# The bias of two linear layers: from a TensorE product with ones to a VectorE addition in PSUM

### What is the reference?

```python
def _L2_ffn_ref(x, CB, SCB, bias):
    out = jnp.einsum('bsk,nk->bsn', x, CB)
    out = out * (SCB * (1.0 / 127.0)) + bias
    return out

def _L3_ffn_ref(x, w_freq_real, w_freq_imag, bias):
    w = jax.lax.complex(w_freq_real, w_freq_imag)
    x_freq = jnp.fft.fft(x, axis=-1)
    y_freq = jnp.einsum('bnd,do->bno', x_freq, w)
    y = jnp.real(jnp.fft.ifft(y_freq, axis=-1))
    return y + bias

    ...
    x = x + _layernorm(_L2_ffn_ref(_layernorm(x, axis=-1), L2_ffn_CB, L2_ffn_SCB, L2_ffn_bias), axis=-1)
    ...
    x = x + _layernorm(_L3_ffn_ref(_layernorm(x, axis=-1), L3_ffn_w_freq_real, L3_ffn_w_freq_imag, L3_ffn_bias), axis=-1)
```

### Which lines change?

The row of ones and its products go. The bias is loaded into all 128 partitions, and VectorE adds it to the four tiles of a row in PSUM before it takes their statistics.

```diff
-        bias, ones = sb("bias", [1, DIM]), sb("ones", [1, P])
+        bias = sb("bias", [P, DIM])
...
-            sp.dma_start(bias[:, :], row_of(bias_dram)).then_inc(loaded, 16)
+            sp.dma_start(bias[:, :], row_of(bias_dram).broadcast_to([P, DIM])).then_inc(loaded, 16)
...
-            pool.memset(ones[:, :], 1.0).then_inc(consts, 1)
...
                 for j in range(TPB):
                     for k in range(KC):
-                        pe.matmul(py[:, b % 2, j, :], xT[:, b % 2, k, j * P:(j + 1) * P], w[:, k, :], start=k == 0, stop=False)
-                    last = pe.matmul(py[:, b % 2, j, :], ones[:, :], bias[:, :], start=False, stop=True)
+                        last = pe.matmul(py[:, b % 2, j, :], xT[:, b % 2, k, j * P:(j + 1) * P], w[:, k, :], start=k == 0, stop=k == KC - 1)
                 last.then_inc(y_ready, 1)
...
-            pe.wait_ge(consts, 1)
...
                     dve.wait_ge(y_read, b - 1)
+                chain.link(dve.tensor_tensor(py[:, b % 2, :, :], py[:, b % 2, :, :], bias[:, :].unsqueeze(1).broadcast_to([P, TPB, DIM]), ALU.add))
                 row_stats_of(b + 2, [py[:, b % 2, j, :] for j in range(TPB)] + (tiles_of(b + AHEAD) if b + AHEAD < BATCH else []))
```

More of the change, by code:

```diff
@@ L3374, in linear_layer @@
         py = ctx.enter_context(nc.psum_tensor(f"{name}_py", [P, 2, TPB, DIM], F32))
-        loaded, w_ready, w_acc, consts = sem("loaded"), sem("w_ready"), sem("w_acc"), sem("consts")
+        loaded, w_ready, w_acc = sem("loaded"), sem("w_ready"), sem("w_acc")
         stats_done, xn_ready, turned, xT_ready, y_ready, y_read, added = (sem(n) for n in "stats_done xn_ready turned xT_ready y_ready y_read added".split())
```

### What does the profiler show before the change?

The page is one execution under the profiler, slowest core; times in us unless marked ns, Lnnn a source line. Parts: engine busy times, 40 slices in busy tenths (PEclk is TensorE's granted clock), DMA queues, the critical chain, the costliest instruction groups (busy, mean ns, idle before and its releaser), DMA issues. The chain is left out here.

```text
span 6318.4 us, 67988 instructions
## 1 busy us (share of the span) xinstructions
PE 4405.5 (70%) x19653; PEld 2305.4 (36%) x19852; DVE 4502.8 (71%) x10079; ACT 2937.1 (46%) x5784; POOL 2911.4 (46%) x2104
## 2 busy tenths in 40 slices
PE   4400000798867889888889986399388887688887
PEld 2200000455532333333333332266143433344444
DVE  6699999454166999999999997512676665355554
ACT  3222222113426666666666662344144444387783
POOL 1289898102236888788788875112311110200001
PEclk7655555898878999999999999599598988699997
DMA  1200000001532444444444444323322221243431
GB/s 32 80 0 0 1 0 0 16 0 53 153 101 97 142 139 145 139 149 142 150 143 147 148 142 136 104 80 89 95 71 70 73 65 30 42 75 65 74 51 34
DMA packets 287925, 517.22 MB, mean 82 GB/s; under 512 B 36785, under 2 KB 196978, under 8 KB 287314
## 3 DMA queue, kind: packets, MB, share of 16 engines
q1 hardware_dynamic: 262226, 466.80, 25.4%
q0 software_dynamic: 12288, 33.57, 1.7%
q10 hardware_dynamic: 13056, 12.59, 0.6%
HBM read 428.56 MB, written 84.28 MB: 81 GB/s over the span
## 5 line engine op out<-in xcount | busy, mean ns | idle before, releaser
L1873 POOL TENSOR_TENSOR scans_G<-scans_G,scans_Cs 128x1024 f32<-128x1024 f32 x512 | 1223.3, 2393 | 361.4 <-DVE scans_G L1949 358.1
L1949 DVE TENSOR_TENSOR_SCAN scans_G<-scans_dA,scans_B 128x1024 f32<-128x1024 f32 x512 | 1169.3, 2284 | 57.5 <-ACT scans_dA L1723 5.6
L1571 PE MATMUL scans_py<-scans_G,ident 128*128 128x512 f32 x2048 | 987.7, 605 | 7.5 <-POOL scans_G L1873 4.8
L1723 ACT ACTIVATE scans_dA<-scans_delta,scans_A 128x511 f32<-128x511 f32 x1024 | 669.3, 717 | 254.7 <-DVE scans_G L1949 253.2
L1941 DVE TENSOR_TENSOR scans_B<-scans_B,scans_du 128x1024 f32<-128x1024 f32 x512 | 617.7, 1207 | 4.0 <-PE scans_B L1559 2.3
L1571 PEld LDWEIGHTS scans_py<-scans_G,ident 128*128 128x128 f32 x2048 | 391.3, 193 | 369.9 <-issue 284.2
L1559 PE MATMUL scans_B<-scans_parts,scans_pick 128*128 128x512 bf16 x940 | 292.2, 386 | 228.8 <-DVE scans_G L1949 223.1
L3297 DVE CUSTOM_DVE_ANT_0 causal_prob<-causal_far,causal_pscore 128x384 f32<-128x384 f32 (+3 forms) x512 | 243.5, 485 | 279.1 <-PE causal_pscore L3060 270.2
L480 PE MATMUL scan_pk<-ident,qkv 64*128 64x64 f32 x384 | 51.9, 317 | 542.9 <-ACT scan_kqv L508 509.9
L525 ACT ACTIVATE scan_seen<-scan_states 128x1024 f32<-128x1024 f32 x128 | 131.0, 1024 | 617.6 <-DVE scan_states L637 470.9
L2822 ACT ACTIVATE lsh_prob<-lsh_pscore,lsh_top 128x512 f32<-128x512 f32 x256 | 175.7, 686 | 449.5 <-DVE lsh_top L2901 448.6
(11 more groups left out here) (502 smaller groups left out, 10361.7 us busy)
## 6 DMA issues: line engine op xcount, KB each, us to landing
scans_Cs<-c_rows SPq DMA_DIRECT2D x512, 512.0 KB, 3.7
lsh_stack<-lsh_query_parts SPq DMA_DIRECT2D x256, 128.0 KB, 3.1
causal_stack<-qk_parts SPq DMA_DIRECT2D x256, 128.0 KB, 6.7
lsh_others<-lsh_angles SPq DMA_DIRECT2D x64, 256.0 KB, 4.3
sorted_x<-scan_blank SPq DMA_DIRECT2D x2, 6144.0 KB, 28.9
moe_xs<-sorted_x SPq DMA_DIRECT2D x48, 256.0 KB, 3.2
moe_sorted_y<-moe_ys ACTq DMA_DIRECT2D x48, 256.0 KB, 3.7
qk_parts<-causal_parts SPq DMA_DIRECT2D x24, 512.0 KB, 4.5
```

Of the source, the lines that this page charges most:

```text
L1571: done = pe.matmul(py[:, c % 2, :], core.ident[:, :], G[:, s % REUSE, i, :], start=False, stop=q == NQ - 1 and i == Q - 1)
L1723: done = act.activation(dA[:, s % RING, i, 1:], delta[:, p, c, 1:], ACT.Exp, scale=A[:, side(b), c, Q * q + i:Q * q + i + 1])
L1873: pool.tensor_tensor(G[:, s % REUSE, :, :], G[:, s % REUSE, :, :], Cs[:, s % RING, :, :], ALU.mult).then_inc(hc_ready, 1)
L1949: dve.tensor_tensor_scan(flat(G[:, s % REUSE, :, :]), flat(dA[:, s % RING, :, :]), flat(B[:, s % 2, :, :]), 0.0, ALU.mult, ALU.add).then_i ...
```

### How long did it take before?

| what | value |
|---|---|
| time, median of 3 runs (lowest to highest) | 6318.42 us (6309.97 to 6319.09) |
| time of the profiled execution | 6320.28 us |
| its span | 6318.4 us |
| mean granted TensorE clock | 0.842 |
| TensorE / VectorE busy over the whole span | 4405.5 us (70%) / 4502.8 us (71%) |
| stage `l2f`, first product to last start of one | 5366.0 to 5449.9 us |
| stage `l3f`, first product with `xT` to last start of one | 6216.2 to 6304.4 us |
| VectorE waiting for products in `l2f` / `l3f` | 45.9 us / 47.9 us |

### What did the forecast say?

TensorE was taken to limit the two linear stages, then a loop through PSUM buffers, VectorE and ScalarE; 2 x (14 - 2.5) = 23 us less than 6318 gave 6295 us, range 6276 to 6311.

### Faster or slower?

Change in run time: -0.54%.

| | before | after |
|---|---|---|
| time, median of 6 runs (lowest to highest) | 6316.88 us (6309.97 to 6319.16) | 6281.73 us (6270.94 to 6290.98) |
| ratio of after to before, 95% interval | | 0.9946 (0.9933 to 0.9959) |
| profiled execution: time, span | 6320.28, 6318.4 us | 6281.71, 6279.9 us |
| stage `l2f`: first product to last finishing activation, starts | 5366.0 to 5456.2: 90.2 us | 5364.5 to 5437.5: 73.0 us |
| stage `l3f`: the same | 6216.2 to 6310.9: 94.7 us | 6200.4 to 6272.4: 72.0 us |

The change saves 35 us by the medians. Between the two profiled executions it is 38.6 us, and the two stages alone account for 17.2 + 22.7 = 39.9 us; the rest of the kernel differs by 1 us.

The account below looks back on a forecast made before the run.

Parts of the forecast that it names:

- TensorE is the limit of the two stages: Both linear stages, about 90 us each: TensorE busy 10.00 of 10 us in most stretches, VectorE's statistics waiting 47.9 us in the last.
- What is removed from TensorE: Per batch row, products with ones: 4 x 0.62 us at full clock, 4 x 1.15 at half, thus 2.5 to 4.6 us.
- what is left: Per batch row, the product after the change: 4 x 1.06 = 4.3 us at full clock, 8.0 at half.
- Both clocks mixed as now: Linear stages: full and half clock stay mixed as before the change, giving 9.1 us a row.
- A loop through VectorE and ScalarE takes over: PSUM buffer's return through product, VectorE, ScalarE: 16.2 or 19.9 us for two rows, 8.1 or 10.0 us a row.
- Eight rows at that pace: Each linear stage: eight rows at 9.1 us instead of 10.9 save 8 x 1.8 = 14 us.
- The addition costs 1.25 us a row and 2.5 us at start and tail: VectorE's 128x1024 addition in PSUM takes about 1.25 us a row; start and tail each pay one, some 2.5 us a stage.
- Slower through a clock that stays at half: Both stages: TensorE waits every row, clock stays at half, a row takes 10.8 us, the added tail leaves 6322 us.
- a clock at full level throughout: Both linear stages at full clock: together they would save 40 us, giving 6278 us.

### Why was the prediction right in direction and too small in size?

**Main cause.** TensorE was the limit of the two linear stages, and the third product of each tile, the row of ones with the bias, cost it more than that product's own busy time: its one-row form also held up the products beside it. Changing that third product from 1 row to 128 rows, with the same number of matmuls and no VectorE work, alone made the kernel 0.67% faster (0.48 to 0.86%); the change made it 0.54% faster (0.41 to 0.67%), 35 us. These are two sets of runs, each against the kernel before in its own set. At full clock a tile of 128 positions took 1.68 us with the one-row product, 1.29 to 1.30 us with a 128-row one and 0.86 us for its two products alone. So of the 0.82 us that the change removes per tile, 0.43 is the third product and 0.39 is two weight loads at the switches of shape, which no longer hide under a running matmul; with the one-row products in pairs, which halves the switches, the tile took 1.49 us. On top of that the granted clock was higher while the products ran, 0.82 and 0.86 in the two stages where it had been 0.72 and 0.70.

The Trainium skill, page "TensorE: Matmul & The Clock Gate", section "Step-by-step: what each phase is for", says that TensorE loads the next tile's weights while this tile's matmul runs, under conditions on row groups and on the background buffer. The traces agree for weights of one shape (loads without a gap) and show the overlap missing at each switch between 1 and 128 rows (0.33 us idle ahead of the load, 0.19 us lost).

Point by point:

- **TensorE is the limit of the two stages: right.** Adding VectorE's addition while keeping the products gave 0.18% more time (0.08 to 0.27%), 9.6 us for 19.7 us of work; relieving TensorE gave the gain.
- **What is removed from TensorE, 2.5 us for a batch row (four tiles) at full clock and 4.6 at half, and what is left, 4.3 and 8.0: this is the reading that failed.** It took the durations of the removed instructions and left those of their neighbours as they were. Removed are 4 x 0.82 = 3.3 us at full clock. At half clock a tile took 3.16 us with the one-row product and 2.56 with the 128-row one; a third of the latter, 0.85, off gives 1.71 for two products, so 4 x 1.45 = 5.8 us are removed. What is left is 3.4 to 3.7 us a row at full clock and, by that sum, 6.8 at half. With the turning of the next row, TensorE's work for a row is 4.3 us at full clock. The prediction said about 6, though its 4 x 1.06 us with 1.04 us for the turning gives 5.3. In the last stage the products with ones were 30.3 us of busy time; beside them the untouched products fell from 50.6 to 35.3 us, and to 38.0 when only the third product was given 128 rows.
- **"Both clocks mixed as now": missed in part.** While the products ran the mean granted clock rose from 0.72 and 0.70 to 0.82 and 0.86. TensorE was busy 84.5 us of 89 before and 42.8 of 62 after in the last stage, 41.7 less. At full clock eight rows would be about 8 x 7.6 = 61 us before and 8 x 4.3 = 34 after (0.87 us of turning each), 26 us less; the other 15 of the 41.7 us are less time at the half level. That split is worked out, not isolated by a run. The low level did not come with an idle TensorE: in the kernel before it was busy 10.00 of 10 us in each stretch from 6270 to 6300 us, and the granted clock stayed at 0.50. With the third product over 128 rows and no other change to TensorE's work the means of the two stages were 0.85 and 0.90; on the same chip, with the one-row products kept and the addition made as well, they were 0.70 and 0.64. So the clock goes with the form of that product, as far as one trace of each kernel can show; whether with its one row or with the gaps at the switches stays open.
- **A loop through VectorE and ScalarE takes over, 8.1 to 10.0 us a row, 9.1 mixed: right.** Rows start 8.9 us apart in the middle of the last stage and 9.2 in the other. ScalarE's copy of the turned input, 0.92 us, was left out of the loop, and was made up by the shorter product.
- **Eight rows at that pace, 8 x 1.8 = 14 us less a stage: this is the term of the sum that was too small.** With two buffers the first two rows and the last two run outside the loop. Eight rows took 61.4 us (6200.4 to 6261.8), not 8 x 9.1 = 73. TensorE, quicker than forecast, ran through those rows at 4.4 to 5 us each in the last stage. From the first product to the last start of one a stage took 83.9 and 88.2 us before and 63.1 and 61.0 after: 20.8 and 27.2 us less, not 14.
- **The addition costs 1.25 us a row and 2.5 us at start and tail: right for the operation, low for the tail.** The operation took 1.23 us. From the start of the last matmul to the start of the last finishing activation it was 6.3 us before and 9.9 after in the first of the two stages, 6.5 and 11.0 in the last, as VectorE still had the row before in hand. So the tails cost 3.6 and 4.5 us, not 2.5. A kernel without the addition and without the product, which adds no bias at all, had the two stages 8.5 us shorter in its trace than the changed kernel.
- **Slower through a clock that stays at half: didn't happen.** The granted clock went up.

Forecast were 2 x (14 - 2.5) = 23 us. The traces have (20.8 - 3.6) + (27.2 - 4.5) = 39.9 us in the stages, and the medians 35. The range, 6276 to 6311, held the 6281.73. The 40 us that the prediction gives for a clock at full level throughout agree with the traces by luck: the clock was at 0.82 and 0.86, and the rows that ran outside the loop made up for it.

How the 12 us between the forecast and the medians divide between exposed loads and granted clock can't be read closer than this: the changed kernel varies by 20 us from run to run (6270.94 to 6290.98), and every stage length is from a single execution.

### What carries over to other kernels?

The busy time of an instruction that is to be removed can be less than what it costs its engine: here 30.3 us of it in the last stage, and TensorE was relieved of 41.7. Look at the spacing of its neighbours with and without it, and at weight loads whose idle time is put down to "issue". The products of 1 row among products of 128 rows exposed a weight load at each switch here (0.19 us each); giving them the same shape gained 0.67%, about as much as moving the bias to VectorE (0.54%), and needs no work of VectorE. When a limit moves to a loop through buffers, count how many turns of that loop there are; with two buffers and eight rows it was not eight.

### What did the runs show of the hardware that was not expected?

A weight load of 1 row takes as long as one of 128 rows (0.184 and 0.190 us medians at the last stage), but is not overlapped with a 128-row matmul ahead of it, nor the other way round.

Small VectorE operations were held up by GpSimd. VectorE's and GpSimd's timelines of the kernel after:

```profile
6215.55 0.64 DVE L3498 BATCH_NORM_AGGREGATE l3f_mv<-l3f_stats 128x2 f32<-128x6 f32 x8
6216.23 1.64 DVE L3501 TENSOR_SCALAR l3f_rs<-l3f_mv 128x8 f32<-128x8 f32 x1
...
6226.60 0.17 DVE L3501 TENSOR_SCALAR l3f_rs<-l3f_mv 128x8 f32<-128x8 f32 x1
...
6233.98 1.65 DVE L3501 TENSOR_SCALAR l3f_rs<-l3f_mv 128x8 f32<-128x8 f32 x1
...
6251.03 2.33 DVE L105 SCALAR_TENSOR_TENSOR l3f_rs<-l3f_rs 128x4 f32<-128x4 f32 x1
```

```profile
6215.50 2.35 POOL L3403 TENSOR_TENSOR X<-X,l3f_tmp 128x1024 f32<-128x1024 f32 x1 [175.75 <-ACT l3f_tmp L3455]
...
6233.26 2.34 POOL L3403 TENSOR_TENSOR X<-X,l3f_tmp 128x1024 f32<-128x1024 f32 x1 [6.55 <-ACT l3f_tmp L3455]
...
6251.00 2.34 POOL L3403 TENSOR_TENSOR X<-X,l3f_tmp 128x1024 f32<-128x1024 f32 x1 [6.51 <-ACT l3f_tmp L3455]
```

An operation on 8 values per partition takes 0.17 us, but 1.64 us when it starts at 6216.23 while GpSimd's addition runs from 6215.50: it ends at 6217.87, GpSimd's at 6217.85. At 6233.98 it is the same, and at 6251.03 an operation on 4 values takes 2.33 us. The Trainium skill, page "SBUF — State Buffer", section "SBUF: two separate sides", says that a GpSimd instruction and a VectorE instruction in a 2-port mode or with two SBUF inputs exclude each other from a shared port pair: the one that starts first has it for its whole length, and the other fully blocks. The ends of these rows agree. Not every VectorE operation is held up: the eight aggregations from 6215.55 on ran under the same GpSimd addition in 0.64 us, as they did at 6208.18, where GpSimd was idle. The kernel before has such a wait as well, 1.46 us at 6234.02. No run here took these overlaps away, so what they cost the kernel was not measured. From before to after the busy time of the one operation grew from 3.0 to 5.7 us in the last stage, and of the other from 4.0 to 6.1.
